# The 32-token recurrence walk with each head on its own 32 partitions, and new merge tables

**Profile.** How to read it: one execution, slowest core, us unless ns; L and a number is a source line. 1 busy time by engine, 2 the same in 40 slices (tenths; PEclk the granted TensorE clock), 3 DMA queues, 4 the chain that set the end, 5 groups by cost and what they waited for, 6 DMA issues and landing times.

```text
span 2699.0 us, 59701 instructions
## 1 busy us (share of the span) xinstructions
PE 2327.2 (86%) x24064; PEld 2065.0 (77%) x24064; DVE 1431.9 (53%) x3444; ACT 1137.4 (42%) x2198; POOL 855.0 (32%) x1008
## 2 busy tenths in 40 slices
PE   4689898968898888898898979989889898898878
PEld 3568786857887778786887868878688787887768
DVE  4566354564546545465545556456454654654541
ACT  3356332533336533274334733347333563333323
POOL 3133332323323233333333333333333333333323
PEclk8789998978999899998999989999899998999889
DMA  7000000000100001000010000100010000000000
GB/s 238 1 1 1 3 15 17 1 1 7 39 6 1 2 17 30 4 1 2 17 33 2 1 4 15 33 1 1 6 30 16 1 1 17 23 4 17 15 11 9
DMA packets 86997, 43.71 MB, mean 16 GB/s; under 512 B 71473, under 2 KB 81585, under 8 KB 86705
## 3 DMA queue, kind: packets, MB, share of 16 engines
q1 hardware_dynamic: 83040, 28.12, 4.1%
q0 software_dynamic: 3664, 11.53, 1.3%
HBM read 27.05 MB, written 12.58 MB: 15 GB/s over the span
## 4 chain that ended last, share of the span: by engine, by line
PE 60%; DVE 25%; issue 6%; POOL 4%; ACT 2%; DMA 2%; SPq 1%; DVEq 0%; POOLq 0%; ACTq 0%
PE F L1288 26%; PE Q L1347 5%; PE F L1268 5%; DVE ti L1137 4%; DVE prod L1135 4%; PE Q L1418 3%; PE F L1310 2%; PE Q L1451 2%; PE Q L1404 2%; PE Q L1381 2%; DVE hid L946 2%; PE Q L1511 1%; PE Q L1478 1%; PE Q L1385 1%; PE Q L1528 1%
## 5 line engine op out<-in xcount | busy, mean ns | idle before, releaser
L601 POOL TENSOR_TENSOR hA_lo<-hid,hA_hi 128x256 fp32r<-128x256 f32 (+1 forms) x384 | 366.5, 955 | 795.0 <-ACT hA_hi L730 463.1
L1288 PE MATMUL F<-hA_hi,h_sb 128*128 128x256 f32 x2048 | 498.5, 286 | 9.4 <-DVEq L949 9.4
L1288 PE MATMUL F<-hB_hi,h_sb 128*128 128x256 f32 x2048 | 496.2, 285 | 5.4 <-POOL hB_lo L601 5.4
L1288 PE MATMUL F<-hA_lo,h_sb 128*128 128x256 f32 x2048 | 489.1, 281 | 0.0
L1288 PE MATMUL F<-hB_lo,h_sb 128*128 128x256 f32 x2048 | 484.7, 279 | 0.0
L1288 PEld LDWEIGHTS F<-hA_hi,h_sb 128*128 128x128 f32 x2048 | 388.7, 190 | 17.8 <-issue 11.0
L1288 PEld LDWEIGHTS F<-hB_hi,h_sb 128*128 128x128 f32 x2048 | 384.4, 188 | 16.1 <-POOL hB_lo L601 7.7
L1288 PEld LDWEIGHTS F<-hA_lo,h_sb 128*128 128x128 f32 x2048 | 390.1, 190 | 0.2 <-issue 0.2
L1268 PE MATMUL F<-xf_hi,w_sb 128*128 128x256 f32 x1024 | 299.9, 323 | 100.8 <-DVEq L949 82.3
L1288 PEld LDWEIGHTS F<-hB_lo,h_sb 128*128 128x128 f32 x2048 | 385.6, 188 | 0.0
L726 ACT ACTIVATE hid<-F,sh_sb 128x256 f32<-128x256 f32 x256 | 121.5, 475 | 465.7 <-PE F L1288 465.1
(11 more groups left out here) (207 smaller groups left out, 4362.8 us busy)
## 6 DMA issues: line engine op xcount, KB each, us to landing
h_sb<-h_dram POOLq DMA_DIRECT2D x2, 4096.0 KB, 23.6
x_sb<-x_dram SPq DMA_DIRECT2D x8, 512.0 KB, 3.9
a_scr<-amv SPq DMA_DIRECT2D x128, 32.0 KB, 1.7
au<-a_scr SPq DMA_DIRECT2D x8, 512.0 KB, 3.2
t_scr<-ti SPq DMA_DIRECT2D x8, 512.0 KB, 2.6
tbd<-t_scr SPq DMA_DIRECT2D x128, 32.0 KB, 2.0
out_dram<-x_sb SPq DMA_DIRECT2D x8, 512.0 KB, 3.0
w_sb<-w_dram POOLq DMA_DIRECT2D x3, 1024.0 KB, 8.0
```

The lines of the kernel that those rows point to most:

```text
L601: pool.tensor_tensor(lo, hid[:, n % 2, 0:w, :], hi.bitcast(F32), ALU.subtract).then_inc(f_lo.handle, 1)
L1288: last = pe.matmul(ps[:, i * TOK:(i + 1) * TOK], w[:, k, o:o + P], part[:, k, :], start=(i == 0 and k == 0 and part is src[0]), stop=(i == ...
```

**Old kernel.**

| What | Before |
|---|---|
| time, median of 3 runs | 2703.6 us |
| time of the profiled execution, its span | 2701.61 us, 2699.0 us |
| granted TensorE clock, mean | 0.932 |
| busy: PE, VectorE (DVE), ScalarE (ACT), GpSimd (POOL) | 86%, 53%, 42%, 32% |
| chain that ended last, by engine | PE 60%, DVE 25%, issue 6%, POOL 4%, ACT 2%, DMA 2% |
| VectorE `u` subtraction, L1165, 32x128, mean of one | 287 ns (two per block) |
| VectorE state spread, L1173, 128x256, mean of one in 1000 to 1600 us | 419 ns |
| VectorE copy of a small result, L1014, 128x40, mean of one in 1000 to 1600 us | 196 ns |
| idle of PE before L1268 (first feed-forward layer) | 100.8 us |

**Task.**

```python
q, k, v = x @ Wq, x @ Wk, silu(x @ Wv)        # 8 heads of 32
k = k / max(norm(k), 1e-12);  beta = sigmoid(x @ Wb)
def step(S, inp):                             # S: one 32x32 state per head
    Sk = einsum('bhk,bhkv->bhv', kt, S)
    S = S + einsum('bh,bhk,bhv->bhkv', bt, kt, vt - Sk)
    ot = einsum('bhk,bhkv->bhv', qt, S)
    return S, ot
o = layernorm(o) * ln_w + ln_b
x = x + o
# ffn, on each of the two places where it is used
h = silu(lin(x, w1)) * lin(x, w2);  h = gelu(lin(h, h1));  h = gelu(lin(h, h2));  x = x + lin(h, w3)
```

**Modification.** Each head keeps its own 32 partitions through the walk. The state `st` is 128x64 and stands as eight 32x32 tiles that are the stationary operand; the moving operand is `-w` and `q` of that head side by side (64 columns), so `-w S` and `q S` come from one set of eight matmuls. They accumulate in the PSUM bank where `u` was formed beforehand, so no subtraction is left: VectorE transposes the 32x32 blocks of the sum (`ur`). The state product goes through PSUM without accumulation there, and VectorE adds it to `st`. Output products are issued per block, eight matmuls each, into the same bank, transposed as a whole tile by TensorE at the next tile. `u` is no longer transposed on TensorE; `k` is transposed by VectorE (`kr`) once per tile. The gram blocks go to one PSUM bank instead of four, and the stores of them to memory are one DMA per tile instead of four. All five tables are replaced.

```diff
-U_AHEAD, WT_AHEAD = 3, 5
+U_AHEAD = 5
 BODY_PLAN = {
-    "pe": ("2 1 2 0 0 0 4 0 0 0 3 0 1 0 3 1 30 2 2 0 1 1 0 1 2 0 0 1 0 3 1 0 2 1 1 0 0 0 3 1 0 1 1 1 0 0 0 "
-             "2 1 1 1 1 1 0 2 1 0 4 0 0 1 0 2 0 5 0 1 0 0 1 0 1 0 4 0 1 0 0 0 0 1 0 3 0 1 0 1 0 0 0 0"),
+    "pe": ("2 1 2 0 0 0 2 0 0 1 0 1 0 1 1 1 30 1 1 1 1 0 1 0 0 1 1 1 0 0 1 1 1 1 0 2 0 2 0 0 2 1 1 2 0 1 1 "
+             "1 0 0 1 1 1 1 1 1 4 1 0 7 1 1 1 0 2 0 3 0 1 0 1 0 1 1 0 3 0 1 0 0 0 0 1 0 3 0 1 0 0 1 1 0 0"),
...
 # ScalarE
-                    act.copy(wT[t % 2].rearrange("p g n -> p (g n)"), Q[1][:, 0:D])
-                    act.copy(uT[:].rearrange("p g n -> p (g n)"), Q[1][:, D:2 * D]).then_inc(d_uwc.handle, 1)
-                    yield wt_step(t)
-                    act.copy(u_sb[t % 2].rearrange("p h d -> p (h d)"), Q[1][:, 0:D]).then_inc(d_ur.handle, 1)
+                        act.activation(kqT[:, t, :, 0, :], Q[1][:, 0:D].rearrange("p (g n) -> p g n", g=G),
+                                       ACT.Copy, scale=-1.0).then_inc(d_ur.handle, 1)
...
+                        act.copy(oT[:].rearrange("p g (c i) -> p c g i", c=NB),
+                                 walk_bank(t - 1)[:, :, :, 1, :]).then_inc(d_oc.handle, 1)
 # VectorE
+                        dve.transpose(kr[:, c].rearrange("p g n d -> p (g n d)"), kT[:].rearrange("p g n -> p (g n)")).then_inc(d_kr.handle, 1)
...
-                        for g in range(G):
-                            us = u_sb[t % 2][s, 4 * g:4 * g + 4].rearrange("p h d -> p (h d)")
-                            last = dve.scalar_tensor_tensor(us, Q[0][ws_rows(c, g), g * P:(g + 1) * P], -1.0, us,
-                                                            ALU.mult, ALU.add)
-                        last.then_inc(d_u.handle, 1)
+                        dve.transpose(ur[:], walk_bank(t)[:, c, :, 0, :]).then_inc(d_u.handle, 1)
...
-                        dve.tensor_tensor(sbd[:].rearrange("p g (h d) -> p g h d", h=4),
-                                          bcast(Q[3][:, 0:G * HD].rearrange("p (g d) -> p g d", g=G), 2, 4),
-                                          bcast(bcast(bdmask[:], 2, HD), 1, G), ALU.mult).then_inc(d_s.handle, 1)
+                        dve.tensor_tensor(st[:], st[:], Q[3][:, 0:G * HD].rearrange("p (g d) -> p g d", g=G),
+                                          ALU.add).then_inc(d_s.handle, 1)
 # TensorE
-                        for g in range(G):
-                            last = pe.matmul(Q[0][ws_rows(c, g), g * P:(g + 1) * P], wT[t % 2][:, g, s], sbd[:, g, :],
-                                             start=True, stop=True)
+                        for h in range(DH):
+                            r, g = slice(HD * (h % 4), HD * (h % 4 + 1)), h // 4
+                            last = pe.matmul(walk_bank(t)[r, c, g], st[r, g, :], kqT[r, t, g, :, s],
+                                             start=False, stop=False, skip_group_check=True)
                         last.then_inc(d_ws.handle, 1)
-                        if c:
-                            query(t, c)
...
-                            last = pe.matmul(Q[3][r, g * HD:(g + 1) * HD], kn[s, t, h, :], u_sb[t % 2][s, h, :],
-                                             start=(n == 0 and g == 0), stop=(n == NT * NB - 1),
-                                             skip_group_check=True)
+                            last = pe.matmul(Q[3][r, g * HD:(g + 1) * HD], kr[r, t, g, c, :], ur[r, g, :],
+                                             start=True, stop=True)
                         last.then_inc(d_sp.handle, 1)
+                        for h in range(DH):
+                            r, g = slice(HD * (h % 4), HD * (h % 4 + 1)), h // 4
+                            last = pe.matmul(walk_bank(t)[r, c, g, 1, :], ur[r, g, :], pc[r, t, c, g, :],
+                                             start=False, stop=(h == DH - 1), skip_group_check=True)
...
-                    for h in range(DH):
-                        for c in range(NB):
-                            s = slice(BLK * c, BLK * (c + 1))
-                            last = pe.matmul(o_bank(t)[s, h * HD:(h + 1) * HD], pc[s, t, h, :], u_sb[t % 2][s, h, :],
-                                             start=False, stop=True, skip_group_check=True)
```

More of the change, by code:

```diff
@@ L278, in hybrid_kernel @@
             uw = sd("uw", [P, NT, 2, DH, HD])
-            pc = sd("pc", [P, NT, DH, BLK])
+            pc = sd("pc", [P, NT, NB, G, BLK])
             kqT = sd("kqT", [P, NT, G, 2, P])
-            kn = sd("kn", [P, NT, DH, HD])
+            kr = sd("kr", [P, NT, G, NB, HD])
+            st = sd("st", [P, G, HD])
             ti = sd("ti", [P, BLK, BLK])
@@ L297, in hybrid_kernel @@
                 kT = s1_("kT", [P, G, P])
-                amv = s1_("amv", [P, DH, BLK])
+                amv = s1_("amv", [P, NB, G, BLK])
             with ExitStack() as d2:
@@ L307, in hybrid_kernel @@
                 tbd = s3_("tbd", [P, DH, P])
[L308 to L313, removed]
+                oT = s3_("oT", [P, G, P])
+                ur = s3_("ur", [P, G, HD])
                 on = xnd
@@ L401, in hybrid_kernel @@
         d_pc = Signal(sem("d_pc"), NT)
-        d_ast = Signal(sem("d_ast"), NT * NB * 16)
+        d_ast = Signal(sem("d_ast"), NT * 16)
         d_aun = Signal(sem("d_aun"), 16)
@@ L415, in hybrid_kernel @@
         d_o = Signal(sem("d_o"), NT)
+        d_oc = Signal(sem("d_oc"), NT)
+        d_oT = Signal(sem("d_oT"), NT)
         d_ost = Signal(sem("d_ost"), NT)
@@ L429, in uw_step, with walk_bank @@
             return D20 + D2_STEPS * (t - 1) + U_AHEAD if t else D20 - 2
[L431 to L442, removed]
+        def walk_bank(t):
+            return Q[2 + 2 * (t % 2)].rearrange("p (c g k i) -> p c g k i", c=NB, g=G, k=2)
         block = ctx.enter_context(nc.Block())
@@ L831, in delta_stage @@
                         act.copy(q_sb[:], Q[0][:, 0:D]).then_inc(d_q.handle, 1)
-                for t in range(NT):
-                    yield uw_step(t)
-                    act.wait_ge(d_uwp.handle, d_uwp.at(b, t + 1))
-                    act.copy(wT[t % 2].rearrange("p g n -> p (g n)"), Q[1][:, 0:D])
-                    act.copy(uT[:].rearrange("p g n -> p (g n)"), Q[1][:, D:2 * D]).then_inc(d_uwc.handle, 1)
-                    yield wt_step(t)
-                    act.wait_ge(d_uTp.handle, d_uTp.at(b, t + 1))
-                    act.copy(u_sb[t % 2].rearrange("p h d -> p (h d)"), Q[1][:, 0:D]).then_inc(d_ur.handle, 1)
+                for t in range(NT + 1):
+                    if t < NT:
+                        yield uw_step(t)
+                        act.wait_ge(d_uwp.handle, d_uwp.at(b, t + 1))
+                        act.activation(kqT[:, t, :, 0, :], Q[1][:, 0:D].rearrange("p (g n) -> p g n", g=G),
+                                       ACT.Copy, scale=-1.0).then_inc(d_ur.handle, 1)
+                    if t:
+                        yield D20 + D2_STEPS * t
+                        act.wait_ge(d_o.handle, d_o.at(b, t))
+                        if t > 1:
+                            act.wait_ge(d_oT.handle, d_oT.at(b, t - 1))
+                        act.copy(oT[:].rearrange("p g (c i) -> p c g i", c=NB),
+                                 walk_bank(t - 1)[:, :, :, 1, :]).then_inc(d_oc.handle, 1)
             own.restart()
@@ L1113, in delta_stage @@
                         if c:
-                            dve.wait_ge(d_ast.handle, d_ast.at(b, c * NB * 16))
-                        gram = QB[:, 2:6, 0:4 * BLK].rearrange("p h (g k i) -> p g h k i", g=G, k=2)
+                            dve.wait_ge(d_ast.handle, d_ast.at(b, c * 16))
+                        gram = Q[5].rearrange("p (c g k i) -> p c g k i", c=NB, g=G, k=2)
                         for g in range(G):
-                            o = slice(4 * g, 4 * g + 4)
-                            last = dve.tensor_tensor(amv[:, o], gram[:, g, :, 0], bcast(lmask[:], 1, 4), ALU.mult)
+                            last = dve.tensor_tensor(amv[:, :, g], gram[:, :, g, 0], bcast(lmask[:], 1, NB), ALU.mult)
                         last.then_inc(d_am.handle, 1)
                         for g in range(G):
[L1122 to L1125, removed]
+                            last = dve.tensor_tensor(pc[:, c, :, g], gram[:, :, g, 1], bcast(umask[:], 1, NB), ALU.mult)
+                        last.then_inc(d_pc.handle, 1)
+                        dve.transpose(kr[:, c].rearrange("p g n d -> p (g n d)"), kT[:].rearrange("p g n -> p (g n)")).then_inc(d_kr.handle, 1)
                 for j in range(BLK - 1):
@@ L1149, in normed_o, with stats_o @@
                         unit_stats(x, t - 1, fmv2[:, 1], f_stats)
+                def stats_o(t):
+                    dve.wait_ge(d_oT.handle, d_oT.at(b, t + 1))
+                    own(dve.bn_stats(dbst[:], Q[0][:, 0:D]))
+                    dve.bn_aggr(dmv[:], dbst[:]).then_inc(d_ost.handle, 1)
                 for t in range(NT):
@@ L1167, in delta_stage @@
```

(138 more changed lines are left out.)

29 lines of the change are left out of this document (10 added, 19 removed), and 58 rows, old and new, of tables (BODY_PLAN, FIRST_PLAN, LAST_PLAN, LATE_PLAN).

**Predicted.** The prediction took TensorE, busy for 86% of the span, to bound the kernel where the change acts. Savings of 35 + 28 + 20 = 83 us gave 2621 us, range 2565 to 2680 us (8 times in 10).

**After the run.** The kernel now needs 5.1% less time.

The changed kernel takes 2566.16 us (median of three runs, 2565.95 to 2568.22) against 2703.6 us, a ratio of 0.9492 (95% interval 0.947 to 0.9513): 137 us faster. The prediction was 2621 us with a range from 2565 to 2680 us; the time lies in the range, 1.2 us above its lower end, and the gain is 1.66 times the forecast one.

What follows compares the result with a forecast made beforehand.

Steps and rivals of the forecast that it cites:

- The four wide matmuls of a block become eight small ones and save 35 us; the rest of the walk's matmuls changes by about nothing: First walk step on TensorE: 0.57 us falls to 0.3 us in 128 blocks, saving 35 us; other walk matmuls about 0.
- The walk's matmuls wait 57 us for VectorE and half of it goes: TensorE's idle time before the walk's matmuls: two VectorE operations per block shrink from 993 to some 400 ns, saving 28 us.
- New tables and a freer VectorE bring 20 us more: TensorE's 100.8 us idle before the first feed-forward layer: VectorE freed of some 63 us and new tables save 20 us.
- The way to slower: Walk results asked for too early, added handovers cancel the matmul saving, waits grow 60 us: 2728 us; slower had chance 0.06.

**Why the prediction was right in its direction and range, and short by 55 us.**

**The main cause.** The larger part of the 137 us comes from the new order in which the streams are issued, the smaller part from the cheaper walk. With the changed walk kept and the old order put back in the state-space part alone, the kernel took 2617.9 us instead of 2566.2: 52 us, the largest single piece that was shown by a run. With the old order and a walk cut to about the new cost (two of four wide matmuls, half of the subtraction and three quarters of the state spread left out) it took 2662.1 us instead of 2705.2: 43 us. That cut walk does not bear the slower gram blocks, which hold TensorE 0.24 us longer per tile in the changed kernel (8 us over 32 tiles), so 43 us is rather high for the walk's own share under the old order. From the other side: with two wide matmuls and two VectorE additions per block put into the changed kernel, more than the old walk cost, it took 2632.5 us, and 73 us of the gain were left.

**"The four wide matmuls of a block become eight small ones and save 35 us; the rest of the walk's matmuls changes by about nothing": mis-sized.** From its first weight load to the next feed-forward load the set holds TensorE for 0.36 us instead of 0.57, which is 27 us over 128 blocks. The output products did stay about level, 0.51 us per tile instead of 0.60. The gram blocks did not: 1.03 us per tile instead of 0.79, which takes 8 us back. Some 22 us are left. The profile's busy time can't confirm that. It fell by 45 us, but 187 us less ran at 1.2 GHz. The run with the old state-space order shows a price for that, 28.3 us of busy time for 97 us more at 1.2 GHz. By that rate, an estimate, 187 us are worth about 55 us, which is more than the whole 45 us.

**"The walk's matmuls wait 57 us for VectorE and half of it goes": near in size, its cause only in part.** The idle time before them fell from 56.9 to 14.3 us, by 43 us and not 28. Shorter VectorE steps (465 ns instead of 993) are the smaller part of it: with two additions of 340 and 375 ns per block put into the changed kernel it took 2590.5 us, 24 us more, with 20 us more of this idle time; and under the old order the halved VectorE steps took only 6 us off it (56.9 to 51.0). The rest goes with the new order, by exclusion.

**"New tables and a freer VectorE bring 20 us more": the step that failed.** VectorE did get freer, by 68 us of busy time (63 were forecast). But the step was sized from one group, the first feed-forward layer, whose idle time did fall by 19.6 us (100.8 to 81.2). The state-space part has no changed instruction, and there TensorE's waits for three tiles that VectorE writes, `xn`, `y` and `seg`, fell by 20.1, 11.5 and 9.2 us. The old table gave VectorE ten feed-forward steps in one go inside that part, the new one never more than four; at `y` TensorE waited 3.0 us in each loop window before and 0.9 us afterwards. With the old order back in that part the waits for `y` and `seg` returned to 21.3 and 12.8 us (that for `xn` stayed away), and the kernel lost 52 us, more than twice what the step had for all tables. That is why the time came out near the lower end of the range; that it still fell inside, by 1.2 us, is luck.

**The clock was left out of the sum.** The profile of the kernel before shows it: a mean of 0.932, and 0.92 in the state-space part of a loop window, where TensorE stood idle for 15.7 of 133.9 us, against 1.00 in the walk, where it stood idle for 6.1 of 78.9 us. Removing idle time paid twice. In the run with the old state-space order 23.6 us of idle time came with 28.3 us of busy time for the same matmuls. In the last 28 us of that part, where TensorE waited 1.9 and 3.0 us, the granted clock was 0.76; in the changed kernel, with 0.9 us for the second wait, it was 0.94. The Trainium skill, page "TensorE: Matmul & The Clock Gate", section "Part 1: The HAM clock gate", says the array's clock has just two states, 1.2 GHz when cold and 2.4 GHz when kept busy; the trace agrees as far as means can: in the first 120 us of the kernel before, where TensorE was busy for 66.8 us, the granted clock was 0.80, and the mean over the span moved from 0.965 to 0.947 when only the order of the state-space part was put back.

**The way to slower (tables that ask too early, more handovers, one gram bank)** did not come: TensorE stands idle for 14.3 us before the walk's matmuls in all. Its sum was also off: 35 us less for the matmuls and 60 us more of waits make the 2728 us it named, but with handovers that cost what the matmuls save it would be 2764 us. That tables can do such harm is real, though. The kernel before with the new order in only some parts took 2826.0 us, 121 us more, with the same instructions. These tables don't hold when they are mixed.

**What stays open.** 43 us for the cheap walk and 52 us for the state-space order leave some 42 us of the 137, if the two add up, which wasn't tried. By exclusion they lie in the order of the first window, of projection, inversion and walk, and in the changed handovers of the walk. Some 20 us of waits are known there but not their cause: the five waits of 3.9 us for `xn` at the start of a state-space block. They are gone in every run with the changed walk, also with the old order put back ahead of the walk or in the state-space part, and they stand in both runs with the old walk. A run with the old order ahead of the walk was 65 us slower, but it had 51.9 us of a wait that neither kernel has, so it sizes nothing. The old order of the walk on the new walk wasn't tried.

**What to carry to other kernels.**

When a change comes with a new issue order, size the order by itself: list every wait of the bound engine, in stages that the change does not touch too, and count what long runs of one stream's steps on a helper engine do to the other stream. Add the clock: where the bound engine idles in short pieces and the granted clock of that stage is below 1.00, a microsecond of idle time that goes can take busy time with it, 1.2 us for 1 in the one run that shows it. Small operations saved on a helper engine and on the bound engine in the same chain can overlap, as here, where two additions alone cost 24 us, and the same two with matmuls that hold TensorE for 66 us cost 66 us together; do not simply add their prices.

**What the runs showed of the hardware.**

**Matmuls on the same tile of the array follow one behind the other; on different tiles they run side by side.** Two 128-column matmuls with 32 stationary columns, four instructions, hold TensorE for 0.34 to 0.35 us when they write different groups of 32 output partitions. This is from the run of the old kernel with two of the four wide matmuls left out; the four loads take 0.14 us together:

```profile
1084.88 0.14 PEld L1508 LDWEIGHTS Q<-xTd,ti 128*32 128x32 f32 x4
1085.23 0.19 PEld L1288 LDWEIGHTS F<-hA_hi,h_sb 128*128 128x128 f32 x1 [0.20 <-issue]
```

In the run of the new kernel with two wide matmuls added, both write the same 32 partitions: the loads take 0.36 us, the last three starting 0.109 us apart, and the two matmuls hold TensorE for 0.55 us.

The gram blocks show the same. They are 32 float32 matmuls on 32x32 tiles in both kernels, with full-size matmuls behind them, at full clock. Before, successive matmuls on one group of 32 rows write changing groups of output partitions, in four PSUM banks:

```profile
984.46 0.69 PEld L1464 LDWEIGHTS Q<-kqT,kT 32*32 32x32 f32 x64 [0.34 <-issue]
985.25 0.19 PEld L1288 LDWEIGHTS F<-hA_hi,h_sb 128*128 128x128 f32 x1
```

Afterwards each group of rows always writes the same 32 partitions, in one bank:

```profile
944.73 0.93 PEld L1451 LDWEIGHTS Q<-kqT,kT 32*32 32x32 f32 x64
945.76 0.19 PEld L1277 LDWEIGHTS F<-hA_hi,h_sb 128*128 128x128 f32 x1
```

0.79 us against 1.03 us. In the second case four loads, one per group of rows, take 0.055 us (0.93 us less one load of 0.10, over 15), which is half of the 0.109 us of a reused tile with twice the columns. So the reused tiles account for the whole pace, as an estimate; no run changes the banks alone. The Trainium skill, page "TensorEngine Tiling (Array Packing)", section "Gotcha 1: PSUM Pressure", states that different row tiles cannot access the same bank simultaneously. The 0.24 us are no measure of that, since banks and tiles changed together.

**A change from full-size matmuls to smaller tiles costs about 0.2 us.** In the kernel before, the loads of full-size matmuls start 0.12 us apart, and the first load of a walk step comes 0.32 us after the last of them:

```profile
1104.33 0.19 PEld L1288 LDWEIGHTS F<-hA_hi,h_sb 128*128 128x128 f32 x1
1104.45 0.19 PEld L1288 LDWEIGHTS F<-hA_lo,h_sb 128*128 128x128 f32 x1
1104.77 0.11 PEld L1511 LDWEIGHTS Q<-xTd,wT 128*32 128x32 f32 x2
```

It is 0.31 to 0.33 us in most of the changes from full size to 32x32 tiles too, in both kernels, while a change from one line of full-size matmuls to another mostly takes 0.11 us. The same page of the Trainium skill, section "Key Properties", says that changing the tiling mode drains TensorE; the trace agrees, with some 0.2 us for such a change.
